# Cross attention and quantised FFN on eight cores: a three-column pow, the bound on the inverse, and a centred second row tile

## The edit

GpSimd's pow for a row tile now has three columns: 127^2 (v + eps) to the power -0.5, and eps^2 (v + eps) to -0.5 and to 0.5; its input is made by one operation from three constant columns. The reciprocal is taken of the group's maximum itself, and the bound is then applied to the inverse (`bound_inverse`) and separately in the step. For tile 0 the order of the calls changes: the reciprocal goes ahead of `add_values(1, 0)`, and tile 1's first maximum goes out. Row tile 1 is centred into a buffer of its own, its largest absolute value is found in one reduction and it is rounded from that buffer; tile 1's maxima and minima in parts are gone, and `store_input_lo(0, 0)` stands ahead of tile 1's mean. On ScalarE, the sign of the second half of weight chunk 1 is taken in two quarters, with the casts of tile 0 between them. Declarations of small tiles and semaphores and repeated wait counts are left out of the diff.

```diff
@@ -113,6 +116,11 @@
         hid_hi = sb("hid_hi", [P, HID, KC, P], F32R, at=late)
         hid_lo = sb("hid_lo", [P, HID, KC, P], F32R, at=late)
         late.close()
+
+        between = ExitStack()
+        sb("in_deq_again", [P, RT, M], at=between)
+        centred = sb("centred", [P, M], at=between)
+        between.close()
         whole = sb("whole", [P, 36 * 256])
 
         nmax = sb("nmax", [P, NT])
@@ -263,16 +272,19 @@
         @block.gpsimd
         def _(pool):
             nc.gpsimd.memset(mean_of_all[:], 1.0 / (F * M)).then_inc(consts_ready, 1)
-            nc.gpsimd.memset(halves[:, 0:1], -0.5).then_inc(consts_ready, 1)
-            nc.gpsimd.memset(halves[:, 1:2], 0.5).then_inc(consts_ready, 1)
+            nc.gpsimd.memset(powers[:, 0:2], -0.5).then_inc(consts_ready, 1)
+            nc.gpsimd.memset(powers[:, 2:3], 0.5).then_inc(consts_ready, 1)
+            nc.gpsimd.memset(eps_cols[:], EPS).then_inc(consts_ready, 1)
+            nc.gpsimd.memset(factors[:, 0:1], QB * QB).then_inc(consts_ready, 1)
+            nc.gpsimd.memset(factors[:, 1:3], EPS * EPS).then_inc(consts_ready, 1)
             nc.gpsimd.memset(ident[:], 0.0).then_inc(ident_ready, 1)
             nc.gpsimd.affine_select(out=ident[:], in_=ident[:], compare_op=ALU.not_equal, fill=1.0, base=0,
                                     pattern=[[-1, P]], channel_multiplier=1)._wait_ge(
                                         ident_ready, 1).then_inc(ident_ready, 1)
-            pool.wait_ge(consts_ready, 3)
+            pool.wait_ge(consts_ready, 6)
 
             def take_x_rstd(t):
-                nc.gpsimd.tensor_tensor(x_rstd[:, t:t + 1], x_var_eps[:, t:t + 1], halves[:, 0:1],
+                nc.gpsimd.tensor_tensor(x_rstd[:, t:t + 1], x_var_eps[:, t:t + 1], powers[:, 0:1],
                                         ALU.pow)._wait_ge(x_var_done, t + 1).then_inc(x_rstd_done, 1)
 
             def shift_x(t):
@@ -283,9 +295,9 @@
                 nc.gpsimd.tensor_scalar(probs[:, i, :], probs[:, i, :], row_inv[:, i:i + 1], 1.0, ALU.mult,
                                         ALU.mult)._wait_ge(inv_ready, i + 1).then_inc(probs_ready[i], 1)
 
-            def take_rstd(t):
-                nc.gpsimd.tensor_tensor(rstd[:, t, :], var_eps[:, t, :], halves[:], ALU.pow)._wait_ge(
-                    var_done, 2 * t + 2).then_inc(rstd_done, 1)
+            def take_bounds(t):
+                nc.gpsimd.tensor_tensor(bounds[:, t, :], var_eps[:, t, :], powers[:], ALU.pow)._wait_ge(
+                    var_done, t + 1).then_inc(bounds_done, 1)
 
             normalise(0)
             normalise(1)
@@ -548,6 +560,18 @@
                 nc.scalar.activation(sign[j][:, cols_of(j, h)], raw[j % RING][:, cols_of(j, h)], ACT.Sign)._wait_ge(
                     raw_loaded[j % RING], 16 * (j // RING + 1)).then_inc(signed[j], 1)
 
+            def quarter(j, h, part):
+                first = cols_of(j, h).start + part * WCOLS // 4
+                return slice(first, first + WCOLS // 4)
+
+            def start_sign(j, h):
+                nc.scalar.activation(sign[j][:, quarter(j, h, 0)], raw[j % RING][:, quarter(j, h, 0)],
+                                     ACT.Sign)._wait_ge(raw_loaded[j % RING], 16 * (j // RING + 1))
+
+            def end_sign(j, h):
+                nc.scalar.activation(sign[j][:, quarter(j, h, 1)], raw[j % RING][:, quarter(j, h, 1)],
+                                     ACT.Sign).then_inc(signed[j], 1)
+
             def sum_abs(j, h=0):
 
                 nc.scalar.activation(raw[j % RING][:, cols_of(j, h)], raw[j % RING][:, cols_of(j, h)], ACT.Abs,
@@ -606,9 +630,10 @@
             take_sign(0, 1)
             sum_abs_first(2, 0)
             take_sign(2, 0, after_sum=True)
-            take_sign(1, 1)
+            start_sign(1, 1)
             store_input_hi(0, 0)
             store_input_hi(0, 1)
+            end_sign(1, 1)
             take_sign(2, 1)
             sum_abs(1, 0)
             sum_abs_first(3, 1)
@@ -725,11 +750,10 @@
                     stats_done, parts_until(t)).then_inc(mean_done, 1)
 
             def take_var(t):
-                dve.wait_ge(mean_done, t + 1)
-                nc.vector.tensor_scalar(var_eps[:, t, 0:1], mean_var[:, t, 1:2], EPS, None,
-                                        ALU.add).then_inc(var_done, 1)
-                nc.vector.tensor_scalar(var_eps[:, t, 1:2], mean_var[:, t, 1:2], EPS, EPS * EPS, ALU.add,
-                                        ALU.mult).then_inc(var_done, 1)
+                if t == 0:
+                    dve.wait_ge(consts_ready, 6)
+                nc.vector.scalar_tensor_tensor(var_eps[:, t, :], eps_cols[:], mean_var[:, t, 1:2], factors[:], ALU.add,
+                                               ALU.mult)._wait_ge(mean_done, t + 1).then_inc(var_done, 1)
 
             def take_above(t):
                 dve.wait_ge(mean_done, t + 1)
@@ -743,18 +767,20 @@
                                                in_above[:, t, :], ALU.add, ALU.max)._wait_ge(
                                                    above_done, t + 1).then_inc(in_max_done, 1)
 
-            def set_input_unit(t):
-                dve.wait_ge(rstd_done, t + 1)
-                nc.vector.tensor_scalar(in_unit[:, t, :], in_max[:, t, :], rstd[:, t, 1:2], 1.0 / QB, ALU.max,
-                                        ALU.mult)._wait_ge(in_max_done, t + 1).then_inc(in_unit_done, 1)
-
-            def invert_input_unit(t):
-                nc.vector.reciprocal(in_inv[:, t, :], in_unit[:, t, :])._wait_ge(
-                    in_unit_done, t + 1).then_inc(in_inv_done, 1)
+            def invert_input_max(t):
+
+                nc.vector.reciprocal(in_over[:, t, :], in_max[:, t, :])._wait_ge(
+                    in_max_done, t + 1).then_inc(in_over_done, 1)
+
+            def bound_inverse(t):
+                dve.wait_ge(bounds_done, t + 1)
+                nc.vector.tensor_scalar(in_inv[:, t, :], in_over[:, t, :], bounds[:, t, 1:2], QB, ALU.min,
+                                        ALU.mult)._wait_ge(in_over_done, t + 1).then_inc(in_inv_done, 1)
 
             def set_input_step(t):
-                nc.vector.tensor_scalar(in_step[:, t, :], in_unit[:, t, :], rstd[:, t, 0:1], None,
-                                        ALU.mult)._wait_ge(in_unit_done, t + 1).then_inc(in_step_done, 1)
+                dve.wait_ge(in_max_done, t + 1)
+                nc.vector.tensor_scalar(in_step[:, t, :], in_max[:, t, :], bounds[:, t, 2:3], bounds[:, t, 0:1],
+                                        ALU.max, ALU.mult)._wait_ge(bounds_done, t + 1).then_inc(in_step_done, 1)
 
             def half(ap, h):
                 return grouped(ap)[:, h * G // 2:(h + 1) * G // 2, :]
@@ -766,6 +792,20 @@
                 nc.vector.scalar_tensor_tensor(half(in_int[:, t, :], h), half(xs[:, t, :], h), mean_var[:, t, 0:1],
                                                half_spread(in_inv[:, t, :], h), ALU.subtract, ALU.mult)._wait_ge(
                                                    in_inv_done, t + 1).then_inc(in_int_done, 1)
+
+            def centre():
+
+                nc.vector.tensor_scalar(centred[:], xs[:, 1, :], mean_var[:, 1, 0:1], None, ALU.subtract)._wait_ge(
+                    mean_done, 2).then_inc(centred_done, 1)
+
+            def find_centred_max():
+                nc.vector.tensor_reduce(in_max[:, 1, :], grouped(centred[:]), AX.X, ALU.max,
+                                        apply_absolute_value=True)._wait_ge(centred_done, 1).then_inc(in_max_done, 1)
+
+            def round_centred(h):
+                nc.vector.tensor_tensor(half(in_int[:, 1, :], h), half(centred[:], h),
+                                        half_spread(in_inv[:, 1, :], h), ALU.mult)._wait_ge(
+                                            in_inv_done, 2).then_inc(in_int_done, 1)
 
             def dequantise_input(t, h):
                 dve.wait_ge(in_step_done, t + 1)
@@ -886,10 +926,9 @@
             take_var(0)
             take_above(0)
             find_input_max(0)
+            invert_input_max(0)
             add_values(1, 0)
-            set_input_unit(0)
-            take_top(1, 0)
-            invert_input_unit(0)
+            bound_inverse(0)
             set_input_step(0)
             round_input(0, 0)
             round_input(0, 1)
@@ -897,21 +936,18 @@
             dequantise_input(0, 1)
             add_values(1, 1)
             take_stats(1, 0)
-            take_top(1, 1)
             take_stats(1, 1)
-            take_low(1, 0)
+            store_input_lo(0, 0)
             take_mean(1)
-            take_low(1, 1)
-            take_above(1)
+            centre()
             take_var(1)
-            store_input_lo(0, 0)
-            find_input_max(1)
+            find_centred_max()
             store_input_lo(0, 1)
-            set_input_unit(1)
-            invert_input_unit(1)
+            invert_input_max(1)
+            bound_inverse(1)
             set_input_step(1)
-            round_input(1, 0)
```

(24 more changed lines are left out.)

## The computation

```python
x = x + xattn(layernorm(x), ctx)          # scores from ctx, values from x
x = x + ffn(layernorm(x))

def layernorm(x):  m, v = mean(x), var(x);  return (x - m) / sqrt(v + 1e-5)

def quant_act(x):                          # groups of 64 columns
    s = max(abs(x), over the group), at least 1e-5
    return round(x * (127 / s)) * (s / 127)

def bitlinear(x, w):  return quant_act(x) @ (sign(w) * mean(abs(w))).T
def ffn(x):  h = silu(bitlinear(x, w1)) * bitlinear(x, w2);  return bitlinear(h, w3)
```

## Where the time went without the edit

| | |
|---|---|
| time, median of 3 runs | 80.52 us (80.5 to 80.81) |
| the profiled execution's own time | 80.45 us |
| its span, slowest core (all: 77.7 to 78.9) | 78.9 us |
| TensorE matmul busy | 73.7 us (93%) |
| TensorE weight load busy | 53.4 us (68%) |
| VectorE busy | 60.1 us (76%) |
| ScalarE busy | 55.3 us (70%) |
| GpSimd busy | 7.0 us (9%) |
| chain that ended last | TensorE 84%, DMA 7%, VectorE 3% |

### Its profile

How to read it: one execution, slowest core, us unless ns; L and a number is a source line. 1 busy time by engine, 2 the same in 40 slices (tenths; PEclk the granted TensorE clock), 3 DMA queues, 4 the chain that set the end, 5 groups by cost and what they waited for, 6 DMA issues and landing times.

```text
span 78.9 us, 1331 instructions; the slowest of 8 cores (77.7 to 78.9 us)
## 1 busy us (share of the span) xinstructions
PE 73.7 (93%) x370; PEld 53.4 (68%) x370; DVE 60.1 (76%) x149; ACT 55.3 (70%) x72; POOL 7.0 (9%) x18
## 2 busy tenths in 40 slices
PE   2999999999997899999999999999999999999960
PEld 2991875589984648647475655775885888788850
DVE  0000035899999999996999999789999999973860
ACT  0600053699999999999999799699899998204100
POOL 4000000558520030000000000000000000000000
PEclk9999999999999999999999999999999999999999
DMA  0799999999999999138999999920000000000043
GB/s 0 202 160 283 316 320 332 295 336 361 332 316 345 328 328 349 62 62 349 332 224 303 303 341 303 332 120 0 0 0 8 0 0 0 0 4 0 0 137 129
DMA packets 3174, 15.02 MB, mean 190 GB/s; under 512 B 352, under 2 KB 1120, under 8 KB 1632
## 3 DMA queue, kind: packets, MB, share of 16 engines
q1 hardware_dynamic: 2880, 14.42, 56.9%
q10 hardware_dynamic: 288, 0.52, 2.8%
HBM read 14.42 MB, written 0.52 MB: 189 GB/s over the span
## 4 chain that ended last, share of the span: by engine, by line
PE 84%; DMA 7%; DVE 3%; issue 1%; SPq 0%; DVEq 0%
PE bank L389 38%; PE bank L432 17%; DMA wqb<-wq_b 7%; PE bank L344 7%; PE bank L402 4%; PE bank L322 4%; PE bank L304 3%; PE bank L313 3%; PE bank L328 2%; PE bank L416 2%; PE bank L368 1%; PE bank L308 1%; PE bank L360 1%; DVE xs L848 1%; DVE xs L705 1%
## 5 line engine op out<-in xcount | busy, mean ns | idle before, releaser
L548 ACT ACTIVATE sign<-raw 128x1024 fp32r<-128x1024 f32 (+1 forms) x16 | 23.4, 1483 | 0.1
L389 PE MATMUL bank<-sign,in_lo 128*128 128x512 f32 x64 | 18.1, 420 | 0.0
L389 PE MATMUL bank<-sign,in_hi 128*128 128x512 bf16 x64 | 16.0, 388 | 0.0
L389 PEld LDWEIGHTS bank<-sign,in_lo 128*128 128x128 f32 x64 | 11.7, 188 | 3.0
L389 PEld LDWEIGHTS bank<-sign,in_hi 128*128 128x128 f16 x64 | 5.7, 98 | 7.6 <-issue 1.6
L653 DVE TENSOR_REDUCE abs_sums<-raw 128x1 f32<-128x1024 f32 (+1 forms) x6 | 10.2, 1744 | 0.0
L304 PEld LDWEIGHTS bank<-warm 128*128 128x128 f32 x40 | 7.5, 254 | 3.0 <-issue 2.9
L304 PE MATMUL bank<-warm 128*128 128x128 f32 x40 | 7.9, 344 | 1.5 <-DVE warm L851 1.5
L558 ACT ACTIVATE sign<-raw 128x2048 fp32r<-128x2048 f32 (+1 forms) x5 | 7.9, 1571 | 0.8 <-DMA raw<-w_t 0.8
L584 ACT CAST hid_hi<-bank 128x512 fp32r<-128x512 f32 x8 | 4.7, 585 | 5.0 <-PE bank L402 5.0
L432 PE MATMUL bank<-sign,hid_lo 128*128 128x512 f32 x28 | 8.0, 407 | 0.0
(11 more groups left out here) (77 smaller groups left out, 100.9 us busy)
## 6 DMA issues: line engine op xcount, KB each, us to landing
raw<-w_t SPq DMA_DIRECT2D x12, 1024.0 KB, 13.6
ctxt<-ctx_t ACTq DMA_DIRECT2D x2, 256.0 KB, 4.9
xt<-x_t SPq DMA_DIRECT2D x1, 512.0 KB, 7.6
xs<-x_rows SPq DMA_DIRECT2D x1, 512.0 KB, 8.7
out<-xs SPq DMA_DIRECT2D x4, 128.0 KB, 1.8
wkb<-wk_b SPq DMA_DIRECT2D x1, 128.5 KB, 3.4
wqb<-wq_b SPq DMA_DIRECT2D x1, 128.5 KB, 5.9
```

Of the source, the lines that this page charges most:

```text
L389: mm = nc.tensor.matmul(PROJ_BANK[(u, y)][:], (in_hi, in_lo)[part][:, t, k, :], upper_halves(signs) if part == HI else signs, start=(k == ...
L548: nc.scalar.activation(sign[j][:, cols_of(j, h)], raw[j % RING][:, cols_of(j, h)], ACT.Sign)._wait_ge(raw_loaded[j % RING], 16 * (j // RIN ...
```

## Forecast, written ahead of the run

TensorE, fed by VectorE, was taken to bound the kernel through a 0.9 us wait for tile 0's in_deq; roundings 0.33 us earlier gave 80.52 - 0.33 = 80.19. Predicted 80.18 us, range 79.9 to 80.5.

## Measured

The edit saved 0.68% of the run time.

| | before | after |
|---|---|---|
| time, median of 20 runs each | 80.67 us | 80.22 us |
| ratio to before | | 0.9932 (95%: 0.9907 to 0.9958) |
| the profiled execution's own time | 80.45 us | 80.44 us |
| its span, slowest core (all cores) | 78.9 us (77.7 to 78.9) | 78.9 us (77.4 to 78.9) |
| VectorE busy | 60.1 us | 59.6 us |

The ratio is worth 0.55 us (0.34 to 0.75). Slow runs, in some of which one die shows a lower clock, are left out of the ratio, not out of the medians. The two profiled executions happen to have the same slowest span; the gain has to be read by stretches, core by core.

A forecast was written before the change was run, and what follows sets the result against it.

The forecast's parts named there:

- the step: VectorE's operation for tile 0 between the bound and the roundings; taken to hold the queue about 0.14 us.
- VectorE feeds TensorE through one wait: After 26 us TensorE's only wait for another engine is 0.9 us, for tile 0's in_deq; savings there should reach the end.
- The sum for tile 0: On VectorE, tile 0's roundings start at about 24.33 us for 24.66 before, 0.33 us earlier.
- The pow of three columns: GpSimd's pow for tile 0, estimated at 0.84 us, from 23.09 to 23.93 us.
- the start of the bound: On VectorE, the bound on tile 0's inverse starts at about 24.05 us, 0.10 us of hand-over behind the pow.
- merge: The two var_eps operations ahead of tile 0's pow become one, so the pow can start about 0.07 us earlier.
- the vanished maximum: Tile 1's first maximum, 0.41 us on VectorE, among the operations tile 0's roundings stood behind before the change.
- The step that failed: TensorE doesn't wait for tile 1's in_deq; its coming over half a microsecond earlier protects the gain and adds nothing.
- the sign taken in quarters: ScalarE takes tile 0's casts about 0.5 us earlier, but TensorE's warming products cover that time already.
- The strongest way to a slower kernel: Tile 1's in_deq comes later; half a microsecond late gives 80.9 us; slower by over 0.5% had chance 0.07.

## Afterwards

### Why the prediction was right about the time, and where its reasons missed

The prediction said 80.18 us, 0.33 us faster, all of it from one wait of TensorE for tile 0's quantised input. Measured were 80.22 us and a gain of 0.55 us (0.34 to 0.75), so the forecast gain lies just under the interval of the measured one. That the time itself came so close is in part luck: the forecast went out from 80.52 us, the kernel before ran at 80.67 us beside the changed one, and 0.9932 of 80.52 us would be 79.97 us. A gain of over 0.5%, which came, had a chance of 0.45 in it, and a time within 0.5% had 0.48. The main cause of the measured gain is that row tile 1's maxima and minima left VectorE's queue: with tile 1 centred and its largest absolute value taken in one pass, VectorE's calls in the order that follows from it, and nothing else changed, the kernel ran at 0.995 of the time of before (0.9919 to 0.9981), 0.40 us faster. With the three-column pow and the bound on the inverse alone it ran at 0.9994 (0.9961 to 1.0027). Read from TensorE's timeline, its wait for tile 0 fell from 0.93 to 0.73 us with tile 1 centred alone, and the time from there to the first sum of scales (its product that adds up the absolute values of the first weight matrix) from 9.98 to 9.86 us. That is 0.32 of the 0.60 us found in this way for the whole change; other places of tiles in memory make 0.2 and the new arithmetic 0.07.

- That VectorE feeds TensorE through one wait, and that what is taken from it reaches the end: right. TensorE's wait for tile 0's `in_deq` (its quantised input, brought back to float32) fell from 0.93 to 0.665 us on all eight cores.
- The sum for tile 0, 0.33 us: 0.27 us were measured. The mis-sized term is the step: it held the queue for 24.06 - 23.87 = 0.19 us where the prediction gave bound and step 0.14 us each, so that from the bound to the roundings it is 24.06 - 23.73 = 0.33 us for 0.28. The pow of three columns took 0.86 us for an estimated 0.84, and it started 0.05 us earlier against TensorE's last product of the values, for 0.07. The prediction's own terms give 24.03 us for the start of the bound where it wrote about 24.05, and with that a gain of 0.35 us.
- Whose gain that is: the prediction put pow, merge, bound and the vanished maximum into one sum. Moving that one maximum behind tile 0's roundings in the old kernel cut the wait from 0.93 to 0.73 us, 0.20 of the 0.27. The pow and the bound give 0.065 us once the maximum is gone (0.73 to 0.665) and cost 0.05 us while it is there (0.98).
- The step that failed: that TensorE doesn't wait for row tile 1 and its earlier input protects the gain and adds nothing. The timeline of matmuls was packed, but the weight load for the first sum of scales idled 0.37 us, filed under issue and not as a wait for an engine. It waited for tile 1's first `in_lo`, the remainder of its input that VectorE writes. By that TensorE's stretch from tile 0's turn to behind this sum was 0.135 us too long (9.98 to 9.845 us). One reduction of 256 columns put behind tile 1's last dequantising in the changed kernel gave 9.99 us again, so it is the lateness of VectorE's tile 1 work that counts, and not the earlier place of `store_input_lo(0, 0)`, which stayed; the maximum moved to behind tile 0's roundings in the old one gave 10.31 us, so that the 0.20 us won were lost and the kernel took 1.0033 of the time of before (0.9997 to 1.0068).
- The Trainium skill, page "Perfetto Trace Analysis", section "Identifying Dependency Chains", says that an instruction that waits on several engines may have separate semaphore instructions put ahead of it. By that one looks behind an idle stretch named issue for such waits. The trace agrees: five waits stand ahead of this load, the first for `in_lo`. In the kernel before, this first wait passed 0.04 us behind the end of `in_lo`, and the other four followed 0.11 us apart, for sums that were there already. Where the load idled it started 0.95 to 0.96 us behind the start of `in_lo`, in the kernel before and with the extra reduction alike. So much of the delay is the row of waits itself; whether the wait for `in_lo` put last would have saved it wasn't tried.
- Missed altogether: the larger constant tiles moved the tiles behind them in memory. On undisturbed cores TensorE took 42.71 us for 42.91 from the first sum of scales to the end; with the places alone changed it took 42.75 us in the median, though the kernel's time, at 0.9985 of the time of before (0.9956 to 1.0014), can't show so little. The three terms sum to 0.265 + 0.135 + 0.2 = 0.60 us, for 0.55 measured.
- That the sign taken in quarters lets ScalarE take tile 0's casts about 0.5 us earlier, and that this lies off the path: the second half is right within 0.06 us. The first cast started 0.45 us behind the start of TensorE's turn of tile 0 and with the sign whole 0.59 us, so the quarters make it 0.14 us earlier, not 0.5. With the sign whole the changed kernel ran at 0.9926 of the time of before (0.9897 to 0.9955), with the quarters at 0.9932 (0.9907 to 0.9958).
- The strongest way to a slower kernel, tile 1's input coming later: it came 0.32 us earlier against TensorE's turn of tile 0, on all eight cores, and so 0.58 us earlier by the clock, where over half a microsecond was forecast. Where tile 1 was made later, with the maximum moved, the kernel did lose its gain.

Part of the gain isn't seen on every core. In the profiled execution after the change, cores 3 and 7 met a new wait of TensorE, of 0.29 and 0.36 us, and their last stretch was 43.55 and 43.62 us; on cores 2 and 4 it was 43.00 and 43.04 us. The timeline of ScalarE on core 7 shows where it comes from:

```profile
50.32 1.92 ACT L582 ACTIVATE sign<-raw 128x2048 fp32r<-128x2048 f32 x1 [1.58 <-DMA raw<-w_t]
52.14 0.18 ACT L582 ACTIVATION_READ_ACCUMULATOR sign<-raw 128x1 f32 x1
52.23 0.57 ACT L608 CAST hid_hi<-bank 128x512 fp32r<-128x512 f32 x1
```

VectorE then waits 1.10 us for the cast, and TensorE for VectorE:

```profile
52.83 0.69 DVE L870 TENSOR_TENSOR hid_lo<-bank,hid_hi 128x512 fp32r<-128x512 f32 x1 [1.10 <-ACT hid_hi L608]
```

```profile
58.09 0.63 PE L414 MATMUL bank<-ident,hid 128*128 128x128 f32 x4 [0.36 <-DVE hid L865]
```

In the kernel before ScalarE waited at most 0.77 us for that weight chunk, and TensorE didn't feel it. A wait of 1.2 us also came up on core 4 with the places alone changed and one of 1.4 us on core 5 with tile 1 centred alone, so it isn't the change's own. With the sign whole, and TensorE as early, no core waited longer than 0.76 us. Each of these is one profiled execution; whether an earlier TensorE meets the wait more often stays open.

### What to carry to other kernels

Before a gain is put down to a change's arithmetic, ask what it lets go from the queue ahead of the critical instruction: here one reduction of 0.33 us for the other tile made three quarters of the gain at tile 0, and moving it within the queue only carried the wait to the next meeting point. A packed timeline of matmuls isn't proof that TensorE waits for nothing: read its weight loads too, and the waits that stand in the program ahead of one that idles. Waits in a row take time one by one even where what they wait for is there. Where fractions of a microsecond count, allocate new small tiles behind the large ones, or compare with the places held fixed.

### What the runs showed of the hardware

The mean time of a matmul of 512 columns with float32 weights depended on where the tiles lie: 420 to 418 ns with `in_lo`, 408 to 405 with `hid_hi` and 406 to 405 with `hid_lo`, from nothing but larger constant tiles ahead of them, while those with float16 weights stayed at 388 ns. The mean for `in_lo` was 420 ns on every core of the three kernels with the old places, and 418 or 419 ns on every core of the five with the new ones. Over the program this was about 0.2 us of TensorE's time. Which tile's place or which boundary matters wasn't tried. The Trainium skill, page "SBUF — State Buffer", section "Operand start alignment", says that an operand must start at a multiple of its element size, and that this "is about legality, not speed". The tiles here keep that rule in both kernels, and the time moved, so the rule doesn't tell the two apart.

GpSimd's pow took 0.56, 0.70 and 0.86 us for one, two and three columns. A VectorE operation of 128x8 took 0.18 us with one column scalar and one operation, 0.23 us with a column scalar and a constant (two operations), and 0.29 us with two column scalars; it held the queue for 0.12, 0.14 and 0.19 us.

A wait of TensorE's weight loads that stands as an instruction of its own took 0.11 us of their queue, its semaphore being there already: four of them followed one another at 34.80, 34.91, 35.02 and 35.12 us on core 1 of the kernel before.
